# Turns of a first attention with norms and gathers spaced further apart, and its last product with stationary weights

### What is the reference?

```python
def _L0_tok_ref(x, W):
    out = jnp.take(W.T, x, axis=0)
    mask = (x != PAD_IDX)[..., None]
    return jnp.where(mask, out, jnp.zeros((), dtype=out.dtype))

def _L0_attn_ref(x, Wq, Wk, Wv):
    ...
    scores = jnp.einsum('bqd,bkd->bqk', Q, K) / jnp.sqrt(jnp.float32(D))
    attn = jax.nn.softmax(scores, axis=1)
    out = jnp.einsum('bqk,bkd->bqd', attn, V)
    return out
...
h = _L0_tok_ref(x, L0_tok_W)
h = h + _L0_attn_ref(_layernorm(h, axis=-1), L0_attn_Wq, L0_attn_Wk, L0_attn_Wv)
h = h + _L0_ffn_ref(_layernorm(h, axis=-1), ...)
h = h + _L1_attn_ref(_layernorm(h, axis=-1), ...)
h = h + _L1_ffn_ref(_layernorm(h, axis=-1), ...)
```

### Which lines change?

The setup gathers the first sixteen tiles in place of eight, and straight into `hidden`; the masking is then done in place, and the two buffers of rows and the copies of indices go. In the loop GpSimd saves the second norm of pair n-2, masks pair n+3, gathers pair n+4 in two halves with the first norm's root of pair n+2 between them, and computes the second norm's root of pair n-1 last. VectorE does the second normalisation one turn later, between the maxima of the key tiles 2 and 3, and the first norm's statistics of pair n+2 earlier in the turn. The last product keeps 128 x 128 blocks of the weights stationary and moves the 64 columns of the values, so that its result has tokens first; the copy `oT` and its transposes go. Declarations of semaphores and buffers are left out here.

```diff
--- before.py
+++ after.py
...
-            for tile in range(2 * T):
+            for tile in range(4 * T):
                 nc.gpsimd.indirect_dma_start(
-                    out=t["gathered_rows"][:, tile, :], out_offset=None, in_=a["table"],
+                    out=t["hidden"][:, tile, :], out_offset=None, in_=a["table"],
                     in_offset=bass.IndirectOffsetOnAxis(ap=t["token_ids"][:, tile:tile + 1].bitcast(U32), axis=0),
                 ).then_inc(gathered, 16)
-            pool.wait_ge(gathered, 2 * T * 16)
+            pool.wait_ge(gathered, 4 * T * 16)
...
-            def gather(n):
-                v = n % 2
+            def gather(n, tiles):
+                if n >= 6:
+                    pool.wait_ge(embedded, n - 3)
+                for j in tiles:
+                    tile = n * TILES + j
+                    nc.gpsimd.indirect_dma_start(
+                        out=t["hidden"][:, tile, :], out_offset=None, in_=a["table"],
+                        in_offset=bass.IndirectOffsetOnAxis(ap=t["token_ids"][:, tile:tile + 1].bitcast(U32), axis=0),
+                    ).then_inc(gathered[n % 4], 16)
+
+            def embed(n):
                 if n >= 2:
-                    pool.wait_ge(embedded, n - 1)
-                nc.gpsimd.tensor_copy(ids[v][:, :], t["token_ids"][:, n * TILES:(n + 1) * TILES]).then_inc(ids_ready, 1)
-                pool.wait_ge(ids_ready, n)
-                for j in range(TILES):
-                    nc.gpsimd.indirect_dma_start(
-                        out=rows[v][:, j, :], out_offset=None, in_=a["table"],
-                        in_offset=bass.IndirectOffsetOnAxis(ap=ids[v][:, j:j + 1].bitcast(U32), axis=0),
-                    ).then_inc(gathered[v], 16)
-
-            def embed(n):
-                if n:
-                    pool.wait_ge(gathered[n % 2], (n + 1) // 2 * 16 * TILES)
-                nc.gpsimd.tensor_tensor(tiles_of(t["hidden"], n), rows[n % 2][:, :, :],
+                    pool.wait_ge(gathered[n % 4], (n + 2) // 4 * 16 * TILES)
+                nc.gpsimd.tensor_tensor(tiles_of(t["hidden"], n), tiles_of(t["hidden"], n),
                                         spread(not_pad[:, n * TILES:(n + 1) * TILES], D), ALU.mult).then_inc(embedded, 1)
 
             def reciprocal_root(k, ready, done, n):
@@ -308,22 +302,26 @@
 
             pool.wait_ge(masked_pads, 1)
             embed(0)
-            gather(1)
+            embed(1)
             reciprocal_root(0, var1, rstd1, 0)
-            embed(1)
-            gather(2)
             reciprocal_root(0, var1, rstd1, 1)
+            gather(2, range(TILES))
+            embed(2)
+            gather(3, range(TILES))
             for n in range(PAIRS):
-                if n >= 1:
-                    reciprocal_root(1, var2, rstd2, n - 1)
-                if n + 2 < PAIRS:
-                    embed(n + 2)
+                if n >= 2:
+                    save_normed(n - 2)
                 if n + 3 < PAIRS:
-                    gather(n + 3)
-                if n >= 1:
-                    save_normed(n - 1)
+                    embed(n + 3)
+                if n + 4 < PAIRS:
+                    gather(n + 4, range(T))
                 if n + 2 < PAIRS:
                     reciprocal_root(0, var1, rstd1, n + 2)
+                if n + 4 < PAIRS:
+                    gather(n + 4, range(T, TILES))
+                if n:
+                    reciprocal_root(1, var2, rstd2, n - 1)
+            save_normed(PAIRS - 2)
             reciprocal_root(1, var2, rstd2, PAIRS - 1)
             save_normed(PAIRS - 1)
             pool.wait_ge(x2_saved, PAIRS)
@@ -373,7 +371,7 @@
                 link(nc.vector.reciprocal(inv_sum[:, :, :], weight_sum[n % 2][:, :, :]))
                 dve.wait_ge(v_ps, n + 1)
                 if n:
-                    dve.wait_ge(pv_ps, n)
+                    dve.wait_ge(o_ps, n)
                 nc.vector.tensor_tensor(values[:, :, :, :], ps_v[:, :].rearrange("p (k u d) -> p u k d", k=T, u=2),
                                         inv_sum[:, :, :].unsqueeze(3).to_broadcast([P, 2, T, D]), ALU.mult) \
                     .then_inc(v_ready, 1)
@@ -381,7 +379,7 @@
             def add_outputs(n):
                 h = tiles_of(t["hidden"], n).rearrange("p (u j) d -> p u j d", u=2)
                 dve.wait_ge(o_ps, n + 1)
-                nc.vector.tensor_tensor(h, ps_o[:, :].rearrange("p (j u d) -> p u j d", j=T, u=2), h, ALU.add) \
+                nc.vector.tensor_tensor(h, ps_pv[:, :].rearrange("p (j u d) -> p u j d", j=T, u=2), h, ALU.add) \
                     .then_inc(h_added, 1)
 
             def stats2(n):
@@ -405,19 +403,20 @@
                 if n + 1 < PAIRS:
                     norm1(n + 1)
                 maxima(n, 2)
+                if n >= 2:
+                    norm2(n - 2)
                 maxima(n, 3)
+                if n + 2 < PAIRS:
+                    stats1(n + 2)
                 if n:
                     add_outputs(n - 1)
                     stats2(n - 1)
                 if n + 1 < PAIRS:
                     maxima(n + 1, 0)
                 scale_values(n)
-                if n:
-                    norm2(n - 1)
                 if n + 1 < PAIRS:
                     maxima(n + 1, 1)
-                if n + 2 < PAIRS:
-                    stats1(n + 2)
+            norm2(PAIRS - 2)
             add_outputs(PAIRS - 1)
             stats2(PAIRS - 1)
             norm2(PAIRS - 1)
@@ -462,23 +461,19 @@
             def apply(n):
                 pe.wait_ge(v_ready, n + 1)
                 if n:
-                    pe.wait_ge(oT_sb, n)
-                for k in range(T):
+                    pe.wait_ge(h_added, n)
+                for j in range(T):
                     for u in range(2):
-                        last = nc.tensor.matmul(ps_pv[u * D:(u + 1) * D, :], values[:, u, k, :], weights[n % 2][:, u, k, :],
-                                                start=(k == 0), stop=(k == T - 1))
-                last.then_inc(pv_ps, 1)
-
-            def tokens_first(n):
-                pe.wait_ge(oT_sb, n + 1)
+                        for k in range(T):
+                            last = nc.tensor.matmul(ps_pv[:, j * P + u * D:j * P + (u + 1) * D],
+                                                    weights[n % 2][:, u, k, j * P:(j + 1) * P], values[:, u, k, :],
+                                                    start=(k == 0), stop=(k == T - 1))
+                last.then_inc(o_ps, 1)
+
+            def second_features(n):
+                pe.wait_ge(x2_ready, n + 1)
                 if n:
                     pe.wait_ge(x2T_sb, 2 * n)
-                for j in range(T):
-                    last = nc.tensor.transpose(ps_o[:, j * P:(j + 1) * P], oT[:, j * P:(j + 1) * P], t["ident"][:, :])
-                last.then_inc(o_ps, 1)
-
-            def second_features(n):
-                pe.wait_ge(x2_ready, n + 1)
                 to_features(ps_o, x2).then_inc(x2T_ps, 1)
 
             tokens(0)
@@ -491,18 +486,16 @@
                     tokens(n + 1)
                 score(n, 2)
                 score(n, 3)
-                if n:
-                    tokens_first(n - 1)
                 if n + 1 < PAIRS:
                     mix(n + 1)
                     score(n + 1, 0)
                     score(n + 1, 1)
                 apply(n)
-                if n:
-                    second_features(n - 1)
+                if n >= 2:
+                    second_features(n - 2)
                 if n + 1 < PAIRS:
                     project_values(n + 1)
-            tokens_first(PAIRS - 1)
+            second_features(PAIRS - 2)
             second_features(PAIRS - 1)
 
         @block.scalar
@@ -522,10 +515,6 @@
                                          bias=neg_max[:, u, k:k + 1], accum_out=weight_sum[n % 2][:, u, k:k + 1]) \
                         .then_inc(exp_ready[u], 1)
 
-            def copy_oT(n):
-                act.wait_ge(pv_ps, n + 1)
-                nc.scalar.activation(oT[:, :], ps_pv[:, :], ACT.Copy).then_inc(oT_sb, 1)
-
             def copy_x2T(n):
                 act.wait_ge(x2T_ps, n + 1)
                 for u in range(2):
@@ -537,19 +526,17 @@
             copy_mixT(0)
             for n in range(PAIRS):
                 weigh(n, 0)
-                if n >= 2:
-                    copy_x2T(n - 2)
+                if n >= 3:
+                    copy_x2T(n - 3)
                 weigh(n, 1)
-                if n:
-                    copy_oT(n - 1)
                 if n + 1 < PAIRS:
                     copy_xT(n + 1)
                 weigh(n, 2)
                 if n + 1 < PAIRS:
                     copy_mixT(n + 1)
                 weigh(n, 3)
+            copy_x2T(PAIRS - 3)
             copy_x2T(PAIRS - 2)
-            copy_oT(PAIRS - 1)
             copy_x2T(PAIRS - 1)
             act.wait_ge(x2T_sb, 2 * PAIRS)
```

(31 more changed lines are left out.)

### What did one profiled run look like?

One profiled execution on the slowest core, in us unless ns is written; L12 is line 12 of the kernel. 1 busy time (PEld: TensorE's weight loads), 2 busy tenths in 40 slices (PEclk: granted clock), 3 DMA queues, 4 the chain that ended last, 5 costly groups with the idle time before them and its releaser, 6 DMA issues. The chain is left out here.

```text
span 2638.3 us, 49109 instructions
## 1 busy us (share of the span) xinstructions
PE 2070.9 (78%) x11402; PEld 1224.4 (46%) x11402; DVE 2375.5 (90%) x8957; ACT 1753.3 (66%) x3285; POOL 1842.6 (70%) x2825
## 2 busy tenths in 40 slices
PE   3553757888888888888888888888888888888687
PEld 1221324555555545555455555555555555555444
DVE  4652869999999999999999999999999999999554
ACT  2332326777777777777777777777777777777455
POOL 6541437777777777777777777777777777777333
PEclk9876879999999999999999999999999999999899
DMA  1000100000000000000000000000000000000122
GB/s 35 10 7 7 22 12 8 10 10 10 10 10 10 12 10 10 10 10 10 10 10 10 12 10 10 10 10 10 10 10 10 10 12 10 10 10 8 43 68 50
DMA packets 58192, 36.59 MB, mean 14 GB/s; under 512 B 37832, under 2 KB 48588, under 8 KB 58157
## 3 DMA queue, kind: packets, MB, share of 16 engines
q1 hardware_dynamic: 55235, 33.53, 5.5%
q0 software_dynamic: 2048, 2.10, 0.4%
q10 hardware_dynamic: 874, 0.58, 0.1%
HBM read 13.91 MB, written 2.10 MB: 6 GB/s over the span
## 5 line engine op out<-in xcount | busy, mean ns | idle before, releaser
L1012 PE MATMUL c_ps_o<-c_expT,c_vals 128*33 128x128 f32 x5120 | 656.9, 275 | 324.5 <-ACT c_expT L1114 317.6
L1012 PEld LDWEIGHTS c_ps_o<-c_expT,c_vals 128*33 128x33 f32 x5120 | 519.9, 111 | 611.1 <-ACT c_expT L1114 585.7
L1190 POOL TENSOR_TENSOR c_masked<-c_scores,c_masked 128x516 f32<-128x516 f32 x512 | 655.4, 1280 | 2.9 <-ACT c_masked L1104 2.9
L1104 ACT ACTIVATE c_masked<-c_scores,c_shift 128x516 f32<-128x516 f32 x512 | 370.7, 724 | 427.6 <-POOL c_shift L1183 427.6
L993 PE MATMUL c_ps_s<-c_kT,c_qT 128*128 128x512 f32 x1024 | 552.0, 622 | 10.0 <-ACT c_kT L1076 1.3
L1262 DVE MATCH_REPLACE8 c_left<-c_largest,c_left 128x274 f32<-128x274 f32 x1024 | 438.1, 428 | 0.0
L1264 DVE MAX8 c_largest<-c_left 128x8 f32<-128x274 f32 x1024 | 437.4, 427 | 0.0
L1177 POOL TENSOR_TENSOR c_lesser<-c_both,c_greater 128x258 int32<-128x258 int32 x512 | 375.6, 734 | 68.3 <-DVE c_greater L1225 2.4
L1109 ACT ACTIVATE c_masked<-c_masked,c_shift 128x516 f32<-128x516 f32 x512 | 370.8, 724 | 41.2 <-POOL c_masked L1190 41.1
L1183 POOL TENSOR_TENSOR c_shift<-c_largest,c_factors 128x2 f32<-128x2 f32 x512 | 151.8, 296 | 327.9 <-DVE c_largest L1266 327.8
L1114 ACT ACTIVATE c_expT<-c_ps_t 128x640 f32<-128x640 f32 x512 | 357.4, 698 | 2.9 <-PE c_ps_t L1002 2.9
(11 more groups left out here) (186 smaller groups left out, 2646.8 us busy)
## 6 DMA issues: line engine op xcount, KB each, us to landing
c_x_in<-normedT SPq DMA_DIRECT2D x128, 128.0 KB
d_w_routed<-in_w_routed SPq DMA_DIRECT2D x64, 129.0 KB, 2.0
c_w_qk<-w_qk SPq DMA_DIRECT2D x128, 16.2 KB
c_vals<-mem_v SPq DMA_DIRECT2D x128, 0.5 KB
out<-d_result SPq DMA_DIRECT2D x8, 256.0 KB, 2.6
c_w_vm<-w_vm SPq DMA_DIRECT2D x64, 18.3 KB
e_w<-in_w_b SPq DMA_DIRECT2D x32, 32.5 KB, 1.9
e_w<-in_L_ffn_W SPq DMA_DIRECT2D x32, 32.0 KB, 2.0
```

What stands on the lines that cost most here:

```text
L1012: last = nc.tensor.matmul(ps_o[0:HV, j * P:(j + 1) * P], vals[u][:, c, :], expT[j % 2][:, c, :], start=(c == 0), stop=(c == T))
L1104: nc.scalar.activation(masked[j % 2][:, :], scores[u][:, j, :], ACT.Relu, scale=-STEEP, bias=shift[:, j, 1:2]).then_inc(dropped, 1)
L1190: nc.gpsimd.tensor_tensor(masked[j % 2][:, :], scores[u][:, j, :], masked[j % 2][:, :], ALU.subtract) \
```

### What were the times without the change?

| what | before |
|---|---|
| median of three runs | 2641.68 us |
| the profiled execution | 2640.05 us |
| its span | 2638.3 us |
| mean granted TensorE clock | 0.964 |
| busy share PE, DVE, ACT, POOL | 78%, 90%, 66%, 70% |

### Faster or slower?

Slower: a run takes 1.7% more time than it did.

The changed kernel takes 2688.38 us, the median of four runs (2687.53 to 2688.85), against 2641.47 us before: ratio 1.0172, 95% interval 1.0156 to 1.0188, or 46.9 us more. The profiled execution has a span of 2686.1 us against 2638.3 us, 47.8 us more, with a mean granted TensorE clock of 0.948 against 0.964.

The account below looks back on a forecast made before the run. With the gathers out of the VectorE-GpSimd loop, the VectorE-to-TensorE chain and last product were to bound the first attention's turns; +10, -15, +5 and +4 us gave net +4 us, 2646 us, range 2629 to 2664.

Parts of the forecast that it names:

- What bounds the turn: First attention: a VectorE-GpSimd loop with eight gathers, 26.5 us a turn, VectorE idle 8.4 us; the change removes the gathers.
- The start: First attention: the third pair's root moves from 60.9 to 71 us, behind 36 gathers in place of 32; +10 us.
- The turn without its product: First attention: VectorE-to-TensorE chain of 14.0 us, then 0.7 and 1.7 us; 16.4 us, or 13.8 us in the first full turn.
- The product: First attention's last product: from 3.9 us a turn to 64 records of 64 columns, 6.5 us at a faster clock.
- The sum: First attention: start +10, four turns -15, two turns without gathers +5, last product and later second normalisation +4; net +4 us.
- The way to a faster kernel: Last product at 75 ns a record, 4.8 us a turn; seven turns give back 12 us, 2634 us; chance of faster 0.27.

### Why the prediction missed: the product was priced at half of what it cost

The prediction was 2646 us, with 2629 to 2664; the kernel took 2688.4 us. The main cause is the last product in its new form, whose records ran for the most part at half clock. It took 30.9 us before and 108.5 us after, and in the new schedule TensorE's next transposes stand close behind it, so that nearly all of its growth counts. With the old product put back into the new schedule the kernel took 2627.1 us, 14.9 us less than before the change; the product's form alone is worth 61.3 us there, for 63.9 us of product.

- **What bounds the turn.** The prediction read a loop between VectorE and GpSimd, with eight gathers in it, and expected the change to take the gathers out. It did: VectorE's waits for the first norm's root fell from 8.4 us in a turn with gathers to 0.3 us at most, the first and the third pair's aside. In the new schedule with the old product a turn took 19.5 us, against 26.5 us before.
- **The start.** The root of the third pair was put at 71 us, because the setup gathers twice as many tiles and 36 gathers stand ahead of it in place of 32. It was done at 70.7 us. The size is right, the working only in part: the 36th gather ended at 68.6 us, 13.6 us later than the 32nd before the change, but before the change GpSimd then waited 3.95 us for VectorE's statistics, and in the changed kernel the root follows the gather without a wait. That this came to 10 us is in part luck.
- **The turn without its product.** Put at 13.8 us for the first full turn and at 16.4 us for the later ones. From one pair's first transposes on TensorE to the next pair's, the first took 27.8 - 13.9 = 13.9 us, and the four behind it 28.7 - 13.9 = 14.8 us on average: put 1.6 us too high.
- **The product.** This is the step that failed. The new form is 64 matmul records (entries of the trace, two to a matmul) of 64 columns a turn, and the prediction priced them by 64 records of that width in the feed-forward stage, which took 7.1 us: these "make it 6.5 us at a faster clock". It took 108.5 / 8 = 13.6 us. At the full clock it would have been 7.4 us, as one product in the old schedule with the new form shows (7.36 us, clock 1.00), so the record itself was only a little too cheap: 115 ns against 101. The rest, 6.2 us of the 7.1 that were missing, is the clock. In six of the eight turns the product took 13.9 us, 217 ns a record, at a granted clock of 0.50; in the turn from 114.60 us TensorE was busy for 13.66 of 13.66 us of it. The prediction gave no reason for its faster clock, and there was none to be had: the rows that it priced by, sixteen runs of four records of 0.43 to 0.46 us each, already ran at a granted clock of 1.00. So 7.1 us was the price at the full clock, and the question was whether a run of 64 such records would keep it.
- **The sum.** Seven products count; the first, 12.0 us, lies in the wait for the third pair's root. With 13.8 us for 6.5 in these seven (+51) and 1.6 us less in four turns (-6), the forecast of +4 us becomes +49; measured are +46.9. The way to a faster kernel that the prediction named, a product at 75 ns a record, failed in the same step: the records took 115 ns at the full clock and 217 ns at half clock.

Why a record costs this much was tried by doubling the columns behind the same stationary blocks. At half clock a record took 221 ns with 128 columns and 217 ns with 64, and at the full clock a whole product took 7.41 and 7.36 us, so a record's price does not follow the columns that move. That it follows the load of its block fits the weight loads, which were busy all through the product; the width of the block was not varied. And the clock came back within the wider product, though TensorE had waited 4.1 us ahead of it as before: the product fell to 74.0 us and the kernel to 2650.5 us. So the wait for VectorE ahead of the product may explain a low clock at its start, but not that it stayed low. Why the clock stayed low with 64 columns remains open.

The Trainium skill, "TensorE: Matmul & The Clock Gate", section "LDWEIGHTS (loading the stationary operand)", says that a load's time goes by the block's columns, the number of columns over 1.2 GHz. An estimate from that page is 107 ns for 128 columns, 6.8 us for 64 blocks; the trace comes near it at the full clock with 7.36 us, but shows 13.92 us at half clock, and there the measurement decides. The Trainium skill, "TensorE: Matmul & The Clock Gate", section "Why this matters for your kernels", advises to keep TensorE busy continuously to get the full clock. The trace here does not bear it out: the weight loads and matmuls were busy without a gap in the 13.66 us at 0.50. And the Trainium skill, "Trainium Kernel Development and Optimization", section "Performance Expectations", has the busy share of the weight loads as a better gauge than the busy time of the matmuls. The trace agrees: in one product of each form matmuls were busy throughout, but weight loads only 1.17 of 3.69 us in the old form and 13.66 of 13.66 us in the new.

The same product cost the old schedule little: put in there alone, it made the kernel 19.3 us slower for 65.3 us more of product, because the turns with gathers still held an 8.4 us wait for GpSimd that covered it; the loss came in the last turns, which have no gathers. The two halves of the change thus do not add: -14.9 us for the schedule, +19.3 us for the product, +46.9 us together. The schedule took away the slack in which the product would have hidden.

### What carries over to other kernels?

Turning a product around so that the large operand becomes stationary trades moving columns for weight loads: count the stationary blocks, price each at a row with a block of that width, and read that row's granted clock with it. If it is already the full one, as here, price the product at half clock too: a row of four records does not show at which clock a run of 64 will go. Where a change removes a wait, look at what ran in the shadow of that wait, since another part of the same change may need it. Two changes in one are worth pricing apart; here one half alone was a gain.

### What was unexpected of the hardware?

TensorE's granted clock fell from 1.00 to 0.50 in the middle of a product whose loads and matmuls followed each other without a gap (125.0 us in the old schedule with the new product, 57.2 us in the changed kernel), and it stayed there for the 9 to 10 us that were left. With the same stationary blocks, the same wait ahead and twice the columns it rose within the product, so that the product with twice the columns was 34.5 us shorter over eight turns. Nor do the records alone decide it: the first product of the old schedule with the new form ran at 1.00 to its end, 7.36 us, behind the same wait of 0.88 us as the first product of the changed kernel, in which the clock fell. What the chip reacts to in these stretches was not tried further and stays open.
